# 64 or 128 contraction rows in the last pass of each split float16 product of a cross-attention block

**Profiler page.** One profiled execution on the slowest core, in us unless ns is written; L12 is line 12 of the kernel. 1 busy time (PEld: TensorE's weight loads), 2 busy tenths in 40 slices (PEclk: granted clock), 3 DMA queues, 4 the chain that ended last, 5 costly groups with the idle time before them and its releaser, 6 DMA issues.

```text
span 5203.8 us, 129417 instructions
## 1 busy us (share of the span) xinstructions
PE 4841.8 (93%) x45770; PEld 3073.4 (59%) x45770; DVE 3510.5 (67%) x7300; ACT 2292.2 (44%) x3354; POOL 1130.3 (22%) x1285
## 2 busy tenths in 40 slices
PE   3489999999999999999999999999999999999998
PEld 3246665666665666566666666566556566656665
DVE  4667766676666676676766676667667667667662
ACT  2234444444444444444444444444444444444443
POOL 0012221222222222222222222222222222222222
PEclk9789999999999999999999999999999999999999
DMA  4211121121121111112112112112111112111210
GB/s 128 67 40 43 42 45 38 40 46 40 37 46 41 39 44 42 38 44 45 40 41 44 40 39 46 40 38 45 42 38 44 42 38 46 42 39 42 45 36 16
DMA packets 439625, 227.44 MB, mean 44 GB/s; under 512 B 145715, under 2 KB 439557, under 8 KB 439559
## 3 DMA queue, kind: packets, MB, share of 16 engines
q1 hardware_dynamic: 439559, 226.55, 19.3%
HBM read 47.23 MB, written 20.97 MB: 13 GB/s over the span
## 4 chain that ended last, share of the span: by engine, by line
PE 86%; DVE 7%; issue 4%; DMA 1%; ACT 1%; SPq 1%; DVEq 0%; POOL 0%; POOLq 0%; ACTq 0%
PE ps L770 51%; PE ps L966 13%; PE ps L881 7%; PE ps L810 3%; PE ps L764 3%; DVE m_q L1283 2%; PE ps L847 2%; PE ps L857 2%; PE ps L892 2%; PE ps L838 2%; PE ps L830 2%; DVE o_raw L1239 1%; PE ps L734 1%; DVE al L1211 1%; DVE qk_h L1222 1%
## 5 line engine op out<-in xcount | busy, mean ns | idle before, releaser
L524 POOL TENSOR_TENSOR ff_l<-ff_g,ff_h 128x256 fp32r<-128x256 f32 x640 | 469.8, 734 | 3003.8 <-ACT ff_h L673 2996.2
L770 PE MATMUL ps<-ah,w_h 128*128 128x256 f16 x3840 | 1060.2, 276 | 8.6 <-DVE ff_g L1320 2.4
L770 PE MATMUL ps<-ah,w_l 128*128 128x256 f16 (+1 forms) x3840 | 1056.5, 275 | 0.0
L664 ACT ACTIVATE ff_g<-ps,cvec,sc 128x256 f32<-128x256 f32 x640 | 362.4, 566 | 1360.0 <-PE ps L770 1360.0
L1275 DVE TENSOR_REDUCE m_q<-ps 128x4 f32<-128x1024 f32 x640 | 763.8, 1220 | 218.2 <-PE ps L810 218.1
L641 ACT ACTIVATE probs<-ps,sc 128x1024 f32<-128x1024 f32 x640 | 684.4, 1112 | 323.9 <-PE ps L847 323.8
L770 PE MATMUL ps<-al,w_h 128*128 128x256 f16 x2560 | 698.4, 273 | 0.0
L1320 DVE SCALAR_TENSOR_TENSOR ff_g<-ps,cvec,ff_g 128x256 f32<-128x256 f32 x640 | 310.0, 484 | 402.7 <-ACT ff_g L664 397.0
L770 PEld LDWEIGHTS ps<-ah,w_l 128*128 128x128 f16 (+1 forms) x3840 | 369.2, 96 | 299.6 <-issue 269.8
L770 PEld LDWEIGHTS ps<-ah,w_h 128*128 128x128 f16 x3840 | 373.6, 97 | 246.0 <-issue 77.3
L966 PE MATMUL ps<-w_h,ff_h 128*128 128x320 f32 x1280 | 461.6, 361 | 2.7 <-POOL ff_l L524 2.7
(11 more groups left out here) (162 smaller groups left out, 8997.4 us busy)
## 6 DMA issues: line engine op xcount, KB each, us to landing
o_c<-o_raw SPq DMA_DIRECT2D x128, 192.0 KB, 3.6
x_in<-in_x SPq DMA_DIRECT2D x64, 320.0 KB, 2.9
out<-out_sb SPq DMA_DIRECT2D x64, 320.0 KB, 2.3
o_c<-o_raw SPq DMA_DIRECT2D x128, 128.0 KB, 3.6
q<-qk_h SPq DMA_DIRECT2D x256, 48.0 KB, 2.0
k<-qk_h SPq DMA_DIRECT2D x256, 48.0 KB, 2.0
q<-q_h SPq DMA_DIRECT2D x256, 48.0 KB, 2.0
q<-qk_h SPq DMA_DIRECT2D x256, 32.0 KB, 1.9
```

The lines of the kernel that those rows point to most:

```text
L524: nc.gpsimd.tensor_tensor(ff_l[:, m % 2], ff_g[:, m % 2], ff_h[:, m % 2].bitcast(f32), ALU.subtract).then_inc(ffl_done.sem, 1)
L664: nc.scalar.activation(ff_g[:, m % 2], ps_f1[:, N:2 * N], ACT.Gelu, scale=sc[:, D3:D3 + 1], bias=cvec[:, C_W1 + NM + m:C_W1 + NM + m + 1]) ...
L770: last = mm(dst, lhs, rhs, start=(n == 0), stop=(n == len(pairs) - 1))
```

**Old kernel.**

| What | Before |
|---|---|
| median of 3 runs | 5203.11 us (5201.62 to 5208.17) |
| profiled execution, span | 5203.8 us |
| PE (TensorE matmul) busy | 4841.8 us, 93% |
| PEld (TensorE weight load) busy | 3073.4 us, 59% |
| DVE (VectorE) busy | 3510.5 us, 67% |
| ACT (ScalarE) busy | 2292.2 us, 44% |
| POOL (GpSimd) busy | 1130.3 us, 22% |

**Reference program.**

```
h1 = ln(x, n1)                                   # x: 64 x 256 x 320
x  = attn(h1, h1,  q1, k1, v1, o1, heads=20) + x # self attention, weights 320 x 320
h2 = ln(x, n2)
x  = attn(h2, ctx, q2, k2, v2, o2, heads=20) + x # ctx: 64 x 77 x 192
h3 = ln(x, n3)
a, g = split(h3 @ ff_w1 + ff_b1, 2)              # ff_w1: 320 x 2560
return (a * gelu(g)) @ ff_w2 + ff_b2 + x         # ff_w2: 1280 x 320
```

**Patch.** The second tail pass multiplies all 128 rows of the tail slice, and not its first 64, with the low weights. Rows 64 to 127 hold the low half of the features, so low times low of the tail is added to the sum. Every product made by `split_passes` is concerned: per sample 5 for queries and keys, 2 for values, 4 in the two output projections, 3 for the queries and 4 for keys and values of cross attention, and 20 in `ff1`; 38 in all.

```
-            return pairs + [(xh[:, full], wh[:, full]), (xh[0:64, full], wl[0:64, full])]
+            return pairs + [(xh[:, full], wh[:, full]), (xh[:, full], wl[:, full])]
```

**Estimate beforehand.** TensorE was taken to bound the kernel (86% of the chain that ended last). From at most 486 us, some 30, 35 and 15 us came off, leaving about 405 us: 4798 us predicted, range 4725 to 4880.

**After the run.** The edit saved 7.9% of the run time.

The kernel with 128 rows in every last pass took 4795.24 us (median of 4 runs, 4790.05 to 4800.96), beside 5204.57 us before (5201.62 to 5208.17): a ratio of 0.9213, 95% interval 0.9200 to 0.9226, or 409 us less. Every engine ran the same number of instructions, 129417 in all.

A forecast was written before the change was run, and what follows sets the result against it.

The forecast's parts named there:

- a pass costs by its columns and not by its rows: TensorE passes: 64 rows stream as many columns as 128, so by columns alone the change would be worth nothing.
- the switch of rows: Short last pass of each split product: a drain going in and coming out, about 0.10 us each.
- the strongest rival: Drain belongs to the accumulation's end, so it stays: no change or about 5215 us; chances 0.05 within 0.2%, 0.02 slower.
- float32 passes behind a product give back less: Half of the FFN passes: the following float32 pass's longer load may not hide in one pass; some 30 us off.
- flat price: All 2432 short passes: 0.20 us back for each, 486 us at most, before anything is taken off.
- the next FFN tile does not become a wait: FFN tile start: VectorE's product ends 0.44 us before it, against 0.1 us that the tile moves up.
- some 50 us are lost on query, key and short products: Attention: some 35 us off for query and key products between waiting or 64-row units, some 15 us for short key products.

**Why the prediction was right.**

The main cause is shown: TensorE loses 0.10 us or more each time it goes from passes over more than 64 rows to a pass over 64, and again on the way back. Each of the 2432 products paid the way in, and 35 of the 38 of a sample the way back. Three numbers show it. With the short passes kept but two of them set side by side in each FFN tile, so that two of four changes fell away, the kernel took 5025.70 us in place of 5210.58. With 65 rows in place of 64 it took 4804.83 us, nearly the 4795.24 of 128 rows. And with 128 rows the last pass of a product starts 0.10 us after the one before it, where it took 0.21.

**That a pass costs by its columns and not by its rows: right.** In the trace passes of 64, 65 and 128 rows last 0.27 or 0.28 us with 256 columns. The low times low rows that the change adds cost nothing that a run shows.

**That the switch of rows is what costs, 0.10 us in and 0.10 us out: right in the cause, too wide in the wording.** The prediction said "whenever the number of rows switches". From 128 to 65 rows costs nothing; the step is at half of the array. The Trainium skill, TensorEngine Tiling (Array Packing), Key Properties, puts it as a drain at a change of the tiling mode; the traces show the time lost at the change, 0.10 us, and not what fills it.

**That the strongest rival, a drain at the end of every accumulation, is unlikely: right.** The last pass of each accumulation now starts 0.10 us after the one before it.

**That float32 passes behind a product give back less (30 us taken off): wrong in sign.** From the last pass to the third float32 pass it was 0.61 us and is 0.41, so 0.20 us came back at that edge and not 0.10 or less. Nine of the ten tiles of a sample have such an edge: 576 x 0.10 = 58 us more than the flat price of 0.20 us a product, not 30 less; so 486 us, 2432 products at that price, were not the most that could come back.

**That the next FFN tile does not become a wait: right.** The idle time at the matmuls and weight loads of the products that is put down to VectorE's product rose from 11.7 us (22 times) to 72.2 us (284 times), which looks like a wait. But the step into the first pass of a tile is 0.22 us in the mean before and after: the idle time was there under another name. In the tile that was read for the prediction 0.44 us of slack were 0.24 us afterwards. In matmuls alone the wait grew from 2.4 us (2 times) to 7.7 us (20 times), all in the last 120 us of the run.

**That some 50 us are lost on query, key and short products: too little.** At a full clock the 1152 products outside `ff1` (the first product of the feed-forward stage, 20 of the 38 of a sample) gave 1.46 us a sample, 93 us, where 2 x 0.10 us each less the 50 would be 180. Three things took more. Behind 8 of these 18 products of a sample the next matmul uses another number of columns or rows (128 x 32, 77 x 32 or 128 x 64, for example), so a change stays, and the way back gives 0.02 us or less. Behind 3 more a unit with 63 or 64 rows follows: it started 0.01 us after the short pass, and now the change stands in front of it. And at two places TensorE now waits longer for other work. Here is one of the three places before and after, the end of a values product and the scores behind it:

```profile
2643.96 0.31 PE L770 MATMUL ps<-wqkv_l,ah 64*128 64x320 f16 x1
2643.97 0.51 PE L847 MATMUL ps<-q,k 64*128 64x256 f16 x4
```

```profile
2661.69 0.30 PE L770 MATMUL ps<-wqkv_l,ah 128*128 128x320 f16 x1
2662.20 0.40 PE L847 MATMUL ps<-q,k 64*128 64x256 f16 x4 [0.21 <-DVE ah L1213]
```

Against the flat price the changes that stay or move cost 8 x 0.09 and 3 x 0.20 us a sample, 84 us over 64. The scores shown here come later by some 0.39 us a sample more, 25 us: 0.21 us stand as a wait for VectorE, and 0.19 us came already with the change in `ff1` alone. And the matmuls on the reciprocals of the softmax sums, which VectorE makes, started 0.15 us after the pass before them and now start 0.65 us after it, in the mean over 37 samples: 0.50 us, 32 us over 64.

So the cause was right, and that the sum was close, 405 us forecast and 409 measured, is in part luck, because its errors cancel. The 486 us at the flat price and the 58 at the float32 edges make 544; 84 us of changes that stay or move and 25 and 32 us of later starts come off, which makes 403 us, an estimate from the steps between starts, 6 us below the measured gain. The clock had hardly a part in it: 0.972 before and 0.970 after. By place the terms were off: `ff1` was put at 226 us by the terms of the sum, and with the change there alone the kernel gained 344 us, 303 of it in the steps themselves and the rest from a higher mean clock; the other products were put at 180 us and gave 93.

**What to carry to other kernels.**

A short tail in a chain of matmuls is not cheaper for having half of the rows; if the operands already hold something harmless in the other rows (zeros, or here a small term that belongs to the sum), let the pass run over all of them, and where that can't be done, put short passes next to each other. Look for it where the step between starts is longer than the step in the stretch around it and the weight load stands idle under "issue". Before the sum is made, look at what follows each short pass: the change goes, stays, or moves to the next unit. And before a wait is counted as lost, compare the steps from start to start: idle time can change its name and cost nothing more.

**What the runs showed that was not expected.**

A change in the number of columns of the stationary operand seems to cost as much as one of rows. In the trace after, from a 128\*128 pass to one of 128\*64 it is 0.21 us, and the next step is short again; at this place it is so in every sample at the high clock, but no run varied the columns:

```profile
2641.64 0.27 PE L770 MATMUL ps<-ah,wq_l 128*128 128x256 f16 x1
2641.85 0.30 PE L770 MATMUL ps<-ah,wq_h 128*64 128x256 f16 x1
2641.98 0.27 PE L770 MATMUL ps<-al,wq_h 128*64 128x256 f16 x1
```

The granted clock falls to the lower of its two levels, 1.2 of 2.4 GHz, for stretches of a few us in the attention stage, where TensorE has just waited for VectorE twice, as it does in samples without such a stretch too. In the kernel after, the same 16 passes take 1.93 us in such a stretch and 1.07 a little later. The rows are of the timeline, then one row by window (us, busy time of PE, PEld, DVE, ACT and POOL, granted clock, DMA share, GB/s):

```profile
2451.94 0.39 PE L830 MATMUL ps<-k,q 63*128 63x77 f16 x10 [1.03 <-DVE out_sb L1327]
...
2453.25 0.39 PE L830 MATMUL ps<-k,q 63*128 63x77 f16 x6 [0.63 <-DVE m_q L1283]
2453.66 1.93 PE L881 MATMUL ps<-probs,v 128*32 128x256 f32 x16
...
2457.58 1.07 PE L881 MATMUL ps<-probs,v 128*32 128x256 f32 x16
```

```profile
2454.00:2456.00 2.00, 2.00 (x21) 0.80 (x14) 0.46 (x2) 0.04 (x1) 0.00 (x0) 0.50 0.00 0
```

Not every step has such a stretch, and the share differs from kernel to kernel: with the change in `ff1` alone the mean clock was 0.983. That moved a time by some 40 us, a tenth of what this change is worth, and no run shows why.
